# Windowed attention in blocks of 32 queries by 64 keys, turned as 128x128 blocks

### Which function is being tuned?

```python
# x: (16, 512, 128); 16 heads of 64; window_size = 32
h = layernorm(x) * (1 + ca) + sa
xn = h * rsqrt(mean(h * h) + 1e-6)
q, k, v = split(xn @ w_qkv.T)                       # per head (512, 64)
q, k = apply_rope(q, cos, sin), apply_rope(k, cos, sin)
attn = einsum('bhqd,bhkd->bhqk', q, k) / 8
mask = (q_pos >= k_pos) & (q_pos - k_pos <= 32)
attn = softmax(where(mask, attn, -1e9))
out = einsum('bhqk,bhkd->bhqd', attn, v)
x = x + ga * (out @ w_out.T)
h = layernorm(x) * (1 + cb) + sb
x = x + gb * ffn(h)     # attention of 4 heads, then a mixture of 8 experts: not touched
```

### Which lines change?

Each window becomes 32 queries by 64 keys, sixteen to a sequence. Scores are 16 matmuls a head, of 32 queries by 64 keys (before: 8, of 64 by 96), four windows to a column range of 64, so the tiles of masking, exponents and normalising are 64 columns wide where they were 96. Two column ranges make a block of 128x128, so a slot has four turns in one bank, copied out by one instruction; value products are 32 matmuls with 64 rows of values each (before: 16 with 96). Values are held once unshifted (vn) and once shifted by 32 rows (vs). The loops of all engines are put in another order: on TensorE the turns come behind the projections, and scores and value products end the slot; on VectorE the inverse lies between the two halves of the rope and masking comes last; on ScalarE the exponents come last. The centring of a batch uses another form of VectorE's instruction.

```diff
+WK = 64
...
-        vw = [sbt(p1, f"vw{n}", [WK, NW, 512]) for n in range(2)]
+        vs = [sbt(p1, f"vs{n}", [P, 4, 512]) for n in range(2)]
+        vn = [sbt(p1, f"vn{n}", [P, 4, 512]) for n in range(2)]
...
-        vn = [sbt(p1, f"vn{n}", [P, 512]) for n in range(4)]
         pr = [sbt(p1, f"pr{n}", [P, 2, 4, WK]) for n in range(2)]
-        pT = [sbt(p1, f"pT{n}", [WK, 2, T]) for n in range(2)]
+        pT = [sbt(p1, f"pT{n}", [P, T]) for n in range(2)]
         ms_ = [sbt(p1, f"sm{n}", [P, 2, 4, WK]) for n in range(2)]
...
-        PJ, SC, TR, OB, ACC = banks[0:2], banks[2:4], banks[4:6], banks[6], banks[7]
-        LS, LE, LT, LV, LO, LY = 2, 3, 4, 5, 6, 9
-        SLOTS = NI + LY
+        OB, SC, TR, PJ, ACC = duo, banks[2:4], banks[4], banks[5:7], banks[7]
+        LS, LE, LT, LO, LW, LY = 2, 3, 4, 5, 6, 15
+        SLOTS = NI + 8
+
+        def yt_batch(s):
+            return (s - LY) // G if s >= LY and (s - LY) % G == 0 else None
+
+        def xn_batch(s):
+            return s // G + 1 if s % G == 6 and s // G + 1 < NB else None
...
+        def part(w):
+            g, j = divmod(w, 4)
+            return 2 * (g // 2) + j // 2, 2 * (g % 2) + j % 2
...
+                def shift(n):
+                    half, j = divmod(n, 4)
+                    v = vs[half % 2]
+                    if half >= 2:
+                        sp.wait_ge(s_pv, 4 * half - 4)
+                    elif n == 0:
+                        sp.wait_ge(s_zi, 1)
+                        sp.wait_ge(s_wlo, 3)
+                        sp.wait_ge(s_mk, 6)
+                    sp.wait_ge(s_ve, n + 1)
+                    sp.dma_start(v[32:128, j, :], vn[half % 2][0:96, j, :]).then_inc(s_vd[half % 2], 16)
+                    if j < 3:
+                        sp.dma_start(v[0:32, j + 1, :], vn[half % 2][96:128, j, :]).then_inc(s_vd[half % 2], 16)
...
+                def turn(i):
+                    pe.wait_ge(s_nm, i + 1)
+                    if i == 0:
+                        pe.wait_ge(s_hm, 2)
+                    else:
+                        pe.wait_ge(s_te, i)
+                    for h in range(2):
+                        for m in range(2):
+                            ins = pe.transpose(TR[:, (2 * h + m) * P:(2 * h + m + 1) * P],
+                                               pr[i % 2][:, h, 2 * m:2 * m + 2, :].rearrange("p a k -> p (a k)"), ident[:, :])
+                    ins.then_inc(s_tr, 1)
+
+                def scores(i):
+                    t = qk[i % 2]
+                    if i:
+                        pe.wait_ge(s_mx, 2 * i)
+                    pe.wait_ge(s_add, i + 1)
+                    for w in range(16):
+                        grp, c = part(w)
+                        for h in range(2):
+                            r = slice(64 * h, 64 * h + 64)
+                            o = 64 * grp
+                            ins = pe.matmul(SC[h][32 * c:32 * c + 32, o:o + 64], t[r, 0, 32 + 32 * w:64 + 32 * w],
+                                            t[r, 1, 32 * w:32 * w + 64], start=True, stop=True, skip_group_check=True)
+                    ins.then_inc(s_sc, 1)
+
+                def attend(i):
+                    half = i // 4
+                    if i % 4 == 0:
+                        pe.wait_ge(s_ve, 4 * half + 4)
+                        pe.wait_ge(s_vd[half % 2], 112 * (half // 2 + 1))
+                    if i:
+                        pe.wait_ge(s_ot, i)
+                        pe.wait_ge(s_ol, i)
+                    pe.wait_ge(s_te, i + 1)
+                    for g in range(4):
+                        for jl in range(2):
+                            for h in range(2):
+                                for jh in range(2):
+                                    grp, c = part(4 * g + 2 * jh + jl)
+                                    r = slice(64 * jh, 64 * jh + 64)
+                                    v = (vs, vn)[jl][half % 2]
+                                    k, o = 128 * (i % 4) + 64 * h, (2 * h + grp // 2) * P + 32 * c
+                                    d = 64 * g + 32 * jl
+                                    ins = pe.matmul(OB[64 * h:64 * h + 64, jh, d:d + 32], v[r, g, k:k + 64],
+                                                    pT[i % 2][r, o:o + 32], start=True, stop=True, skip_group_check=True)
+                    ins.then_inc(s_pv, 1)
...
                 for s in range(SLOTS):
                     if s < NI:
+                        project(s)
+                    if 0 <= s - LT < NI:
+                        turn(s - LT)
+                    if 0 <= s - LW < NI:
+                        gather(s - LW)
+                    b = yt_batch(s)
+                    if b is not None:
...
+                    if xn_batch(s) is not None:
+                        to_columns(xn_batch(s))
                     if s < NI:
                         values(s)
+                    if 0 <= s - LS < NI:
+                        scores(s - LS)
+                    if 0 <= s - LT < NI:
+                        attend(s - LT)
...
+                def masked(i):
+                    dve.wait_ge(s_sc, i + 1)
+                    if i == 0:
+                        dve.wait_ge(s_mk, 6)
+                    if i >= 2:
+                        dve.wait_ge(s_exp, 2 * i - 2)
+                    for h in range(2):
+                        for p in range(4):
+                            o = WK * p
+                            ins = dve.tensor_tensor_reduce(ms_[i % 2][:, h, p, :], SC[h][:, o:o + WK], msk[:, min(p, 1), :],
+                                                           1.0, 3.0e38, ALU.add, ALU.min, mn[i % 2][:, h, p:p + 1])
+                        ins.then_inc(s_mx, 1)
+
+                def inverse(i):
+                    dve.wait_ge(s_exp, 2 * i + 2)
+                    if i >= 2:
+                        dve.wait_ge(s_nm, i - 1)
+                    dve.reciprocal(ri[i % 2][:, :], sums[i % 2][:, :]).then_inc(s_ri, 1)
...
                 for s in range(SLOTS):
+                    if s < NI:
+                        rope(s, 0)
+                    i = s - LE
                     if 0 <= i < NI:
+                        inverse(i)
+                    if s < NI:
+                        rope(s, 1)
+                    i = s - LO
+                    if 0 <= i < NI:
+                        dve.wait_ge(s_ot, i + 1)
                         if i >= 2:
+                            dve.wait_ge(s_op, i - 1)
+                        dve.tensor_tensor(otl[i % 2][:, :].rearrange("p (j c) -> p j c", j=2), OB[:, :, 0:256],
+                                          oth[i % 2][:, :].bitcast(F32).rearrange("p (j c) -> p j c", j=2),
+                                          ALU.subtract).then_inc(s_ol, 1)
+                    b = yt_batch(s)
+                    if b is not None:
...
                         dve.tensor_tensor(x1[b % 2][:, :, :], PJ[u % 2][:, :].rearrange("p (j c) -> p j c", j=4),
                                           mod[:, b:b + 1, 2 * C:].to_broadcast([P, 4, C]), ALU.mult).then_inc(s_y, 1)
+                    if xn_batch(s) is not None:
+                        x_low(xn_batch(s))
+                    i = s - LS
                     if 0 <= i < NI:
+                        masked(i)
...
+                    if 0 <= s - LE < NI:
+                        normalised(s - LE)
+                    if 0 <= s - 1 < NI:
+                        rotated(s - 1)
...
                 for s in range(SLOTS):
+                    i = s - LT
                     if 0 <= i < NI:
+                        turned(i)
+                    i = s - LO
                     if 0 <= i < NI:
                         act.wait_ge(s_pv, i + 1)
                         if i >= 2:
                             act.wait_ge(s_op, i - 1)
+                        act.activation(oth[i % 2][:, :].rearrange("p (j c) -> p j c", j=2), OB[:, :, 0:256], ACT.Copy)\
+                            .then_inc(s_ot, 1)
                     b, r = s // G + 1, s % G
                     if b < NB:
                         if r == 3:
                             squares(b)
                         if r == 5:
                             scaled(b)
+                    if xn_batch(s) is not None:
+                        x_high(xn_batch(s))
+                    if s < NI:
+                        keys(s)
...
+                    i = s - LS
+                    if 0 <= i < NI:
+                        exponent(i)
```

More of the change, by code:

```diff
@@ L26 @@
 EPS = 1e-5
-WK, NW = 96, T // 64
+WK = 64
 def program(nc, a, out, debug=None):
@@ L43, in sem @@
             return top.enter_context(nc.semaphore(name))
-        banks = [top.enter_context(nc.psum_tensor(f"bank{i}", [P, 512], F32)) for i in range(8)]
+        duo = top.enter_context(nc.psum_tensor("duo", [P, 2, 512], F32))
+        banks = [duo[:, 0, :], duo[:, 1, :]] + [top.enter_context(nc.psum_tensor(f"bank{i}", [P, 512], F32)) for i in range(6)]
         ident = sbt(top, "ident", [P, P])
@@ L152, in program @@
```

(194 more changed lines are left out.)

101 lines of the change are left out of this document (9 added, 92 removed).

### Where does the old version spend its time?

One profiled execution on the slowest core, in us unless ns is written; L12 is line 12 of the kernel. 1 busy time (PEld: TensorE's weight loads), 2 busy tenths in 40 slices (PEclk: granted clock), 3 DMA queues, 4 the chain that ended last, 5 costly groups with the idle time before them and its releaser, 6 DMA issues. The chain is left out here.

```text
span 1249.4 us, 49597 instructions
## 1 busy us (share of the span) xinstructions
PE 1116.9 (89%) x17489; PEld 910.8 (73%) x17489; DVE 975.4 (78%) x4190; ACT 920.6 (74%) x3404; POOL 856.5 (69%) x685
## 2 busy tenths in 40 slices
PE   4899999999999999999999999579889874598994
PEld 2688888888888888888888887347767664487883
DVE  7999889898898898898888876367767655277775
ACT  2789989989989989989989987457646542355552
POOL 2787877777787787787777856464646667066777
PEclk7999999999999999999999998889878875799998
DMA  6776766766766766766776666251322113675200
GB/s 199 205 182 160 178 174 164 178 171 163 178 167 163 180 175 156 177 175 158 179 177 155 169 169 160 68 180 46 105 95 71 60 73 127 176 191 153 73 29 31
DMA packets 111026, 180.88 MB, mean 145 GB/s; under 512 B 19726, under 2 KB 64177, under 8 KB 110656
## 3 DMA queue, kind: packets, MB, share of 16 engines
q1 hardware_dynamic: 102944, 158.53, 49.2%
q0 software_dynamic: 6400, 16.82, 3.7%
q10 hardware_dynamic: 1440, 2.36, 0.7%
HBM read 35.20 MB, written 24.73 MB: 48 GB/s over the span
## 5 line engine op out<-in xcount | busy, mean ns | idle before, releaser
L612 POOL TENSOR_TENSOR qk<-mm,sw 128x1024 f32<-128x1024 f32 x128 | 304.7, 2380 | 100.8 <-DMA sw<-mm 100.5
L685 ACT ACTIVATE pr<-sm,mn 128x96 f32<-128x96 f32 x1024 | 368.5, 370 | 0.3 <-DVE mn L513 0.3
L618 POOL TENSOR_TENSOR pr<-pr,ri 128x768 f32<-128x768 f32 x128 | 189.4, 1480 | 69.6 <-DVE ri L540 69.4
L501 DVE TENSOR_TENSOR mm<-bank,cos 128x512 f32<-128x512 f32 x256 | 175.3, 685 | 70.2 <-PE bank L324 60.2
L685 ACT ACTIVATION_READ_ACCUMULATOR pr<-sm,mn 128x1 f32 x1024 | 201.7, 197 | 0.0
L513 DVE CUSTOM_DVE_ANT_0 sm<-bank,msk 128x96 f32<-128x96 f32 x1024 | 190.9, 251 | 4.0 <-PE bank L350 4.0
L502 DVE TENSOR_TENSOR mm<-bank,sin 128x512 f32<-128x512 f32 x256 | 173.9, 679 | 0.0
L377 PE MATMUL bank<-pT,vw 96*64 96x64 f32 x4096 | 148.3, 226 | 0.0
L377 PEld LDWEIGHTS bank<-pT,vw 96*64 96x64 f32 x4096 | 130.6, 138 | 17.2 <-issue 6.0
L676 ACT ACTIVATE pT<-bank 96x512 f32<-96x512 f32 x256 | 137.4, 588 | 0.5 <-PE bank L392 0.5
L392 PE MATMUL bank<-ident,pr 128*96 128x128 f32 x1024 | 133.5, 274 | 0.0
(11 more groups left out here) (206 smaller groups left out, 2523.0 us busy)
## 6 DMA issues: line engine op xcount, KB each, us to landing
sw<-mm SPq DMA_DIRECT2D x512, 128.0 KB, 2.4
vw<-vn SPq DMA_DIRECT2D x128, 192.0 KB, 2.6
vw<-vn SPq DMA_DIRECT2D x128, 128.0 KB, 2.3
rr<-sorted_scratch SPq DMA_DIRECT2D x72, 192.5 KB
vw<-vn SPq DMA_DIRECT2D x96, 64.0 KB, 2.2
xt<-in_x SPq DMA_DIRECT2D x16, 256.0 KB, 4.1
x_scratch<-x SPq DMA_DIRECT2D x16, 256.0 KB, 2.5
rr<-x_scratch SPq DMA_DIRECT2D x16, 256.0 KB, 2.9
```

The lines of the kernel that those rows point to most:

```text
L501: dve.tensor_tensor(mm[s % 2][:, 0, j, :], PJ[u % 2][:, :], cos[:, :], ALU.mult)
L612: pool.tensor_tensor(qk[i % 2][:, :, 32:], mm[i % 2][:, 0, :, :], sw[i % 2][:, :, :], ALU.add)\
L618: pool.tensor_tensor(t, t, ri[i % 2][:, :].unsqueeze(2).to_broadcast([P, 8, WK]), ALU.mult)\
L685: ins = act.activation(pr[i % 2][:, h, p, :], ms_[i % 2][:, h, p, :], ACT.Exp, scale=-1.0, bias=mn[i % 2][:, h, p:p + 1], accum_out=sums[i ...
```

### How long did it take before?

| what | value |
|---|---|
| time, median of 3 runs | 1257.02 us (1252.74 to 1260.66) |
| the profiled execution's own time | 1251.27 us |
| its span in the profile | 1249.4 us |
| busy in the span: TensorE / VectorE / ScalarE / GpSimd | 1116.9 / 975.4 / 920.6 / 856.5 us |
| GpSimd's normalising, 128x768, mean | 1480 ns |
| ScalarE's copy of turned blocks, 96x512, mean, two a slot | 588 ns |
| VectorE's masking, 128x96, mean, eight a slot; starts (410.46, 410.64, 410.81, 410.99, 411.17) are about 0.178 us apart | 251 ns |
| start of a slot's eight turns, and of the next slot's first projection | 411.08 and 411.87 us |

### What was predicted before the run?

The prediction took a loop over VectorE and ScalarE to bound stage one: 5.2 us a slot, 5.5 with handovers, about 5.65 with batch work, against 5.88. Saving 29 us plus some 6 of draining gave 1220 us, between 1160 and 1252.

### What happened to the run time?

New time over old: 1.0493, so slower.

The changed kernel took 1317.85 us (median of 10 runs, 1310.87 to 1341.14) against 1257.97 us for the kernel before in the same comparison: ratio 1.0493, 95% interval 1.045 to 1.0536. It is slower.

What follows compares the result with a forecast made beforehand.

Steps and rivals of the forecast that it cites:

- the one on records: TensorE, stage one: 32x32 records came at about 10 ns, so twice as many, shorter records need not cost more.
- the sum: Loop over VectorE and ScalarE: 0.58 + 2.6 + 0.2 + 1.2 + 0.6 = 5.2 us a slot, 5.5 with handovers.
- Turns: TensorE, stage one: half as many turns, estimated at 0.4 us a slot where they took 0.76.
- Scores: TensorE, stage one: doubled score records, estimated between 0.55 and 1.1 us a slot where they took 0.82.
- Value products: TensorE, stage one: doubled, shorter records, estimated at 0.55 us a slot where they took about 1.08.
- the three pieces: TensorE's scores, value products and turns, which the change touches; with them TensorE would need 4.7 to 5.3 us a slot.
- the forecast 0.23 us a slot: Stage one: saving per slot, about 5.65 against 5.88 us, giving 29 us over 128 slots.
- The loop over VectorE and ScalarE: Stage one: closed chain from masking through exponents, inverse, second rope half and low part, 5.5 us a slot with handovers.
- the work once per batch: On the loop's path: x_low, the product with the gate and squares, adding about 0.15 us a slot.
- The way named to the other side: Doubled score records cost more, or loop with batch work takes 6.0 us a slot: about 1270 us; slower given 0.11.

### Why was the prediction wrong?

The prediction was 1220 us (1160 to 1252), faster; measured were 1317.85 us, ratio 1.0493.

**The main cause.** In the changed kernel 64 short score records and 64 short value-product records follow each other without a pause, and with their weight loads that is 256 instructions in about 1.9 us. TensorE runs out of instructions inside the value products: it waited 40.9 us there for no semaphore between 60 and 760 us, and each of the 33 stops of over 0.6 us ended 1.2 to 1.8 us after a transfer of the code-loading queue had landed, a multiple of 256 instructions (one transfer's worth) behind the stop before it. After 11 of these 33 the granted clock fell to 0.50 for a while; by the trace's records of the granted clock TensorE stood at half rate for 37.5 of the 700 us (a mean of 0.97), which by estimate is worth 18.8 us. Together that is about 60 us. With nothing changed but three long matmuls (the values' projection) put between the two series, the kernel took 1267.28 us instead of 1317.85, its first stage ended 59.6 us sooner, and the waits fell to 8.6 us, 1.7 of them inside the series, at a clock of 1.00. No loss clear of noise is left then: against the kernel before, that version measured 1.0038 (0.9993 to 1.0084), where the changed kernel measured 1.0493. (The two were compared with the kernel before separately, at 1263.73 and 1257.97 us, so the ratios say more than the difference of the times. The agreement of 60 and 59.6 us is rougher than it looks, for the first stage goes on to about 860 us.)

The Trainium skill, page "Runtime: NRT & Kernel Launch", section "Instruction fetch mechanics", says that engines load code in blocks of 16 KiB, 256 instructions, while they run the block before, and that crossing a boundary is mostly hidden. This trace agrees with the block (3.34 MB in 204 transfers, 16 KB each, and stops a multiple of 256 instructions apart), and does not agree that it stays hidden: 40.9 us in this stretch.

**The step that failed** was the one on records: that 128 records of 32x32 tiles had come in 1.29 us, "so twice as many, shorter records need not cost more". A rate seen in one burst was taken for a rate that lasts. From it the value products were put at 0.55 us; in an undisturbed slot they took 1.06 us, as long as before (1.08), and on top of that came the stops and the half clock, which the sum put at nothing. The trace of the kernel before had a counter-example in the second stage, a few microseconds behind the burst, which the prediction passed over:

```profile
827.73 0.33 PE L1047 MATMUL bank<-fk,fq 32*32 32x32 f32 x29
829.22 1.04 PE L1047 MATMUL bank<-fk,fq 32*32 32x32 f32 x99 [1.16 <-issue]
```

The same kind of series stops 1.16 us for "issue" (the profile names nothing that it waited for), and a code transfer had landed at 827.7 us, 1.5 us before it went on.

**What was sized right, and what not.** Turns: 0.35 us estimated at 0.4 (before 0.79, where the prediction has 0.76). Scores: 0.88 us, in the range of 0.55 to 1.1. Value products: 1.06 us where 0.55 was estimated. Scores and value products together thus took as long as before (1.94 us and 1.90), and all that TensorE saved on the three pieces, about 0.4 us a slot, came from the turns. An undisturbed slot of the changed kernel took 5.37 us on TensorE, and transpositions of about 0.6 us in two of eight slots make that some 5.5, above the 4.7 to 5.3 of the prediction. With the values' projection between scores and value products TensorE was busy 680.07 of 700 us, at 5.90 us a slot over the stage (128 slots, whose copies of turned blocks start from 43.7 to 792.8 us), against 5.88 before. So even with nearly all stops gone it was near its limit again, and nothing of the forecast 0.23 us a slot showed.

**The loop over VectorE and ScalarE** (maskings, exponents, inverse between the rope halves, second half, low part, next maskings) fits what was measured: exponents stood 0.33 us and maskings 0.144 us apart, as estimated, and with half as many records in scores and value products, where TensorE had room and no stops inside its series, four of eight slots took 5.36 us where 5.5 was forecast. A second mis-sized term was the work once per batch: the mean in that run was 5.77 us (104 slots in 600 us), so it added 0.4 a slot and not 0.15. Two of the other slots took 5.7 us, and two 6.6; in these last two a transposition of the inputs or outputs takes one of the two projection banks in turn, and the projection of values then waits for the second rope half, with the scores behind it, as this row of that run's timeline shows:

```profile
155.26 0.50 PE L312 MATMUL bank<-wh,xh 128*128 128x512 f32 x1 [1.32 <-DVE mm L533]
```

The forecast had put only the batch's own instructions on the path, and not this bank. So even with TensorE's work cut by half its records, the gain was about 0.1 us a slot (5.77 against 5.88): that run measured 0.9866, 1246.59 us against 1264.93, not 1220.

**The way named to the other side** was doubled records that cost more, at 1270 us. The direction was that, but the loss over the kernel before was neither in the records' own time (0.88 and 1.06 us, where 0.82 and 1.08 stood before) nor in the loop; it was in the supply of instructions and the clock behind it.

### What carries over to other kernels?

When a matmul is cut into smaller tiles, count instructions against time as well as columns: here a series that used up 256 TensorE instructions in about 1.9 us stopped for 0.6 to 2.3 us at 33 of the 56 places where a code block ended inside its second half, while the same instructions with 0.9 us of long matmuls in their midst hardly did. In a trace, look for an "issue" wait inside an unbroken series of records, and for half-clock matmuls shortly after; count the instructions from one such wait to the next, for a constant block tells code loading from other causes; then try another order before another tiling. A rate read from one burst is no rate for a stage.

### What was not expected of the hardware?

- A stop of TensorE can be paid for twice: after 1.78 us of waiting, long matmuls started 0.43 us apart, in a stretch of 3.0 us at a granted clock of 0.50. Yet waits spread over the slots (95 us in all in the version with half as many records, nearly all of them of up to 1.3 us) left the mean clock at 1.00. The length of a stop alone does not tell: 11 stops of 0.84 to 2.31 us were followed by half clock, and 22 of 0.62 to 1.87 us were not. Why, no run here shows.
- A value-product record over 96 rows with 64 weight columns took 34 ns with 64 moving columns (32 in 1.08 us) and 31 ns with 32 (64 in 2.01 us), so halving the columns alone won almost nothing. In the changed kernel, over 64 rows with 64 weight columns and 32 moving columns, records came about 15 ns apart (eight in 0.12 us). Whether it is the fewer rows, or that one record after the other uses another half of the rows, no run separates.
